# Scan: adding the older groups' sum to the next group's columns one token earlier

**Profile.** How to read it: one execution, slowest core, us unless ns; L and a number is a source line. 1 busy time by engine, 2 the same in 40 slices (tenths; PEclk the granted TensorE clock), 3 DMA queues, 4 the chain that set the end, 5 groups by cost and what they waited for, 6 DMA issues and landing times. The chain is left out here.

```text
span 1979.7 us, 39008 instructions
## 1 busy us (share of the span) xinstructions
PE 1831.8 (93%) x13655; PEld 1503.6 (76%) x13656; DVE 1271.3 (64%) x4643; ACT 820.2 (41%) x2233; POOL 279.4 (14%) x514
## 2 busy tenths in 40 slices
PE   8899998999998999999999998997982989999987
PEld 6567765777777998999999997775542877778854
DVE  7868776888884451122122154676797539999988
ACT  3433334666663111111111102874587434445578
POOL 2001112000001340000000064331000320001022
PEclk9999998999998999999999998998996989999999
DMA  6211112121113712332322121111000031111100
GB/s 235 91 56 43 48 49 86 44 86 44 44 44 103 255 49 83 90 89 86 90 87 87 27 63 55 47 47 65 2 0 0 7 102 36 37 39 40 25 14 31
DMA packets 142595, 124.98 MB, mean 63 GB/s; under 512 B 76896, under 2 KB 121704, under 8 KB 140648
## 3 DMA queue, kind: packets, MB, share of 16 engines
q1 hardware_dynamic: 131576, 107.65, 17.1%
q0 software_dynamic: 3072, 8.39, 1.3%
q10 hardware_dynamic: 7792, 6.95, 1.0%
HBM read 86.39 MB, written 36.63 MB: 62 GB/s over the span
## 5 line engine op out<-in xcount | busy, mean ns | idle before, releaser
L1797 ACT ACTIVATE me_sg<-me_ps_g 128x512 f32<-128x512 f32 x106 | 63.3, 597 | 484.1 <-PE me_ps_g L1662 484.1
L1837 DVE TENSOR_TENSOR me_h<-me_sg,me_ps_u 128x512 f32<-128x512 f32 x106 | 72.9, 687 | 272.6 <-PE me_ps_u L1662 272.6
L1293 ACT ACTIVATE ca_e<-ca_scored,ca_neg_max 128x256 f32<-128x256 f32 x256 | 126.5, 495 | 71.6 <-DVE ca_neg_max L1367 71.6
L1662 PE MATMUL me_ps_g<-me_x_turned,me_w 128*128 128x128 f32 x1184 | 144.7, 275 | 2.6 <-DVE me_x_turned L1857 2.6
L1662 PEld LDWEIGHTS me_ps_g<-me_x_turned,me_w 128*128 128x128 f32 x1184 | 140.6, 192 | 5.9 <-issue 4.3
L1662 PE MATMUL me_ps_u<-me_x_turned,me_w 128*128 128x128 f32 x1184 | 144.3, 275 | 0.0
L1662 PEld LDWEIGHTS me_ps_u<-me_x_turned,me_w 128*128 128x128 f32 x1184 | 138.2, 192 | 0.0
L1670 PE MATMUL me_ps_y<-me_w,me_h 128*128 128x256 f32 x592 | 133.9, 379 | 0.0
L3034 ACT ACTIVATE sc_y_all<-ss_v 128x16 f32<-128x16 f32 x256 | 60.9, 238 | 142.5 <-DVE ss_v L3131 100.5
L1670 PEld LDWEIGHTS me_ps_y<-me_w,me_h 128*128 128x128 f32 x592 | 109.6, 190 | 13.4
L1367 DVE CUSTOM_DVE_ANT_0 ca_scored<-ca_main,ca_mask_add 128x256 f32<-128x256 f32 x256 | 90.8, 421 | 28.6 <-PE ca_main L1236 28.6
(11 more groups left out here) (464 smaller groups left out, 4335.5 us busy)
## 6 DMA issues: line engine op xcount, KB each, us to landing
me_w<-in_L_ffn_w_e SPq DMA_DIRECT2D x24, 1024.0 KB, 8.1
ca_k_list<-kv_out SPq DMA_DIRECT2D x28, 256.0 KB, 2.3
ca_v_list<-kv_out SPq DMA_DIRECT2D x28, 256.0 KB, 2.3
sk_gb<-scan_g_band SPq DMA_DIRECT2D x14, 512.0 KB, 3.7
moe_x_list<-me_zeros SPq DMA_DIRECT2D x1, 5248.0 KB, 20.5
me_x_tile<-moe_x_list SPq DMA_DIRECT2D x152, 32.0 KB, 2.1
moe_y_list<-me_y ACTq DMA_DIRECT2D x37, 128.0 KB, 1.7
ca_kT<-ca_k_list SPq DMA_DIRECT2D x4, 1024.0 KB, 5.1
```

The costliest lines, as they stand in the source:

```text
L1293: nc.scalar.activation(e[:, g % 4, e_, it, :], scored[:, g % 2, e_, it, :], ACT.Exp, scale=-1.0, bias=neg_max[:, g % 2, n:n + 1], accum_ou ...
L1662: last = nc.tensor.matmul(ps[:, j * P:(j + 1) * P], w[:, n, kt, f:f + P], x[:, kt, :], start=(kt == 0), stop=(kt == KD - 1))
L1797: nc.scalar.activation(sg[:, c, :], ps_g[c][:, :], ACT.Silu).then_inc(done, 1)
L1837: nc.vector.tensor_tensor(h[:, c, :, :].rearrange("p j n -> p (j n)"), sg[:, c, :], ps_u[c][:, :], ALU.mult).then_inc(done[c], 1)
```

**Timings so far.**

| | us |
|---|---|
| median of 3 runs | 1981.89 (1979.24 to 1986.81) |
| profiled execution, its own time | 1981.4 |
| its span in the profile | 1979.7 |
| the scan's tokens, first to last | about 1618 to 1892 |
| VectorE busy from 1700 to 1750 us | 49.21 of 50 |
| TensorE busy from 1700 to 1750 us, granted clock | 46.77 of 50, 1.00 |
| ScalarE busy from 1700 to 1750 us | 21.21 of 50 |

**Task.**

```python
def step(W, x_t):
    pre = jnp.einsum('boi,bi->bo', W, x_t)
    y_t = jax.nn.sigmoid(pre)
    dW = jnp.einsum('bo,bi->boi', y_t, x_t) - (y_t ** 2)[..., None] * W
    W_new = W + lr * dW
    return (W_new, y_t)
_, m_traj = lax.scan(step, W_init, jnp.swapaxes(X, 0, 1))
```

**Patch.**

`far` and its addition move from the third token to the end of the second. `far` is computed with the decay up to the second token and added straight into `v`; the third token then decays and adds all five columns ahead of it in the ordinary way, and the special order of the third token goes. In `token`, the wait for `summed` moves from the fourth token's first decay to the third token's decay of the columns ahead. The square stays on VectorE.

```diff
-            def join_older(t, m, add, lft, left_done, first, old):
-                cols = slice(t + 1 + first, t + 1 + old)
+            def join_older(m, a_done):
+                ahead = slice(TG * (m + 1), TG * (m + 2))
...
-                rest_done = step(decayed(lft[:, :, first:old], t, v[:, :, cols], old - first))
-                dve.wait_ge(own, left_done)
-                nc.vector.tensor_tensor(v[:, :, t + 1:t + 1 + first], add[:, :, 0:first], lft[:, :, 0:first], ALU.add
-                                        ).then_inc(v_ready, 1)
-                n = 3 if m < SENT else 1
-                if n > 1:
-                    dve.wait_ge(yz_ready, t)
-                a_done = step(decayed(az[:, m % 2, :, 0:n], t, az[:, m % 2, :, 0:n], n))
-                dve.wait_ge(own, rest_done)
-                step(nc.vector.tensor_tensor(lft[:, :, first:old], lft[:, :, first:old], add[:, :, first:old], ALU.add))
-                if m > 0:
                     dve.wait_ge(acc_ready, m)
                 dve.wait_ge(own, a_done)
                 far_done = step(nc.vector.tensor_tensor(by_batch(far[:, :, :]), past,
                                                         by_batch(az[:, m % 2, :, 0:1]).broadcast_to([P, KD, B, TG]),
                                                         ALU.mult))
-                square(t + 1)
                 dve.wait_ge(own, far_done)
-                summed[0] = step(nc.vector.tensor_tensor(v[:, :, cols], lft[:, :, first:old], far[:, :, :], ALU.add))
+                summed[0] = step(nc.vector.tensor_tensor(v[:, :, ahead], v[:, :, ahead], far[:, :, :], ALU.add))
...
-                dve.wait_ge(own, max(nq_done[t], summed[0]))
+                dve.wait_ge(own, nq_done[t])
                 left_done = step(decayed(lft[:, :, 0:first], t, v[:, :, t + 1:t + 1 + first], first))
-                if i == 2 and m < NG - 1:
-                    join_older(t, m, add, lft, left_done, first, old)
-                    return
...
                 if old > first:
+                    if i == 2 and m < NG - 1:
+                        dve.wait_ge(own, summed[0])
                     left_done = step(decayed(lft[:, :, first:old], t, v[:, :, cols], old - first))
...
                 if t + 1 < S - 1:
                     square(t + 1)
+                if i == 1 and m < NG - 1:
+                    join_older(m, a_done)
```

**Estimate beforehand.** VectorE was taken to bound the scan. To 1981.9 us the prediction added 20.9 us, 13.9 for dependent pairs and 3 plus 4 for accumulator waits, giving about 2002 us, between 1989 and 2013.

**Effect.** Change in run time: +1.5%.

The changed kernel takes 2013.15 us (median of 4 runs, 2009.12 to 2013.28) against 1984.21 us: ratio 1.0148, 95% interval 1.0133 to 1.0163. It is slower by 29 us. The profiled execution has a span of 2011.3 us, 31.6 more than before. The kernel as a whole begins its scan a little earlier or later from run to run (its first square lay between 1616.6 and 1623.7 us in the runs of this study), so the scan is best measured by itself, from the start of the first square to the start of the last addition into `v`: 1619.45 to 1891.68 us before, 1621.41 to 1923.29 us after, 272.23 and 301.88 us. The whole loss, 29.65 us, lies there.

What follows compares the result with a forecast made beforehand.

Steps and rivals of the forecast that it cites:

- The dependent neighbours: VectorE: far and sum, and the third token's left and v, become adjacent; 0.11 us lost each, 63 times, 13.9 us.
- The second pair: VectorE, third token: left and v of 64 columns become dependent neighbours, losing 0.11 us more per group.
- The rival: VectorE scan: pairs lose only 0.05 us each, accumulator always in time, far's gap goes; about 1985 us; within 0.5% had 0.17.

Runs made afterwards that it cites:

- the front half behind: Changed kernel, but in eight groups TensorE's eight products for the front half of the rows stand behind the group's own products: 2007.16 us, ratio 1.0117.

**Why the prediction had the sign right and the size too small.**

A group is four tokens. Here `far` is VectorE's multiplication of TensorE's accumulator by the decay, the sum its addition into `v`, the square the operation that makes -lr y^2 of a token, and `z` the operation of a group with which VectorE sets off TensorE's products into the accumulator. The prediction added 20.9 us to 1981.9 (2002.8, of which it made 2002): 13.9 us for two pairs of dependent operations that become neighbours on VectorE, 7 us for waits for the accumulator. Measured were 29 us.

**The main cause is TensorE's accumulator, which far now asks for before it is there.** With far made from data that lie ready (the older groups' contribution left out of the result), and nothing else changed, the kernel took 1992.73 us instead of 2013.15, and the scan 281.94 us instead of 301.88: 19.9 of the 29.65 us lost. In most groups the accumulator comes no later than before. In an ordinary group with full-width products it is ready 2.36 us behind `z`, its products starting 1.62 us behind `z` as against 1.63 before; in six of the eight groups in which TensorE also turns the front half of the rows (the heavy groups) far starts as it becomes ready, 3.08 to 3.16 us behind `z`, against 3.08 to 3.17 us in the kernel before. What moved is the question: before, far came 3.0 us behind `z`; now it could start 2.2 us behind it. The slack of the old order was 0.6 us in such an ordinary group and none in the heavy ones, and the change moved the question by 0.8 us.

**The step that failed is the size of that term.** The prediction gave the accumulator 7 us: 0.1 us in half of the groups, and 0.5 us in each of the eight heavy groups. For the 0.1 us it let far start 0.14 us behind the square, where the trace of the kernel before has 0.10 or 0.11, so that the wait in the group that it read was 0.13 us and not 0.09; the 0.5 us was read from no row of the trace. The runs say 19.9 us. Taken group by group against the kernel without the wait, it has four parts:
- 6.3 us in 49 ordinary groups. Far is late in 46 of them, not in half: it mostly starts 0.17 to 0.26 us behind the square, against 0.10 or 0.11 us in every group when it waits for nothing.
- 5.5 us in six heavy groups, 0.9 us each, where the term counted 0.5.
- 4.9 us in three groups, two of them heavy, in which TensorE's granted clock stood at 0.50. Far came 3.29 to 4.15 us behind `z` there, and a sigmoid that stood behind a late copy of TensorE's result on ScalarE cost VectorE 1.4 us more. Some 3 of these 4.9 us go with the clock: with the wait kept and the pairs apart, the clock stayed at 1.00 and these groups took 2.9 us less beyond what the pairs explain.
- 3.2 us up to the scan's fifth `z`, in its first 27 us, where TensorE's granted clock stood at 0.50 for some 17 us, against 10 us in the kernel before.

The term had nothing for the last part, nor for the lower clock in the third.

**The dependent neighbours were right as a mechanism and too large as a term.** The prediction put 0.11 us each on two pairs, 13.9 us. In the changed kernel's trace both pairs do start 0.25 to 0.26 us apart. Without any wait for the accumulator a group took 4.41 us against 4.22, and the scan 9.7 us more than before. With the pairs apart as well it took 4.31 us: only 0.10 us per group, 5.7 us of the scan, is the loss of neighbours, and by the traces it is that of the pair far and sum, which start 0.25 us apart where an independent operation follows after 0.14. The second pair's 0.11 us was a step too many: it lies where VectorE would have waited for the sigmoid in any case, as the third token's square follows the sigmoid's end by 0.03 or 0.04 us with that pair as neighbours and with it apart. No run took that pair apart alone. That the new order as a whole cost 0.19 us a group, near the 0.22 of the forecast, is luck: 0.09 us of it is a term that the prediction did not have.

The Trainium skill, "Perfetto Trace Analysis", section "DVE / Act Engine Instruction", says that the end of such an instruction in a profile is the moment when memory has acknowledged all its bytes and the engine pushes its semaphore update, while the next one may already fetch once the arithmetic of the one ahead is done. The trace agrees: in the changed kernel the sum, which waits for far, starts 0.03 us behind far's end (1750.69 + 0.23, sum 1750.95), while in the kernel before the independent square started 0.14 us behind far's start, before far's end.

**That missing term:** counts and sizes of operations stayed, but work left the shade of a sigmoid. Before, 0.55 us of VectorE's work, far among it, lay between the third token's value and its square, of which the sigmoid between them takes 0.48 us in any case. Now far and its sum stand behind the second token's square, where VectorE has y already and everything that follows waits, and the shade is no longer filled. With the accumulator's waits and the neighbours both removed, a group took 4.31 us against 4.22, the kernel 1.0014 of the time before (1.0004 to 1.0023), and the scan 4.0 us more. The rows place it: ahead of that square 0.13 us are now lost, where the kernel before lost 0.05 us at the same place, between the addition ahead of far and far (0.19 us for 0.14). No run tested it by itself.

**The rival** had it that neighbours lose only 0.05 us, that the accumulator is always in time, and that the gap of 0.19 us ahead of far goes away, 1985 us in all. The first is refuted by the rows (0.25 us apart instead of 0.14), though its sum of 0.10 us for two pairs is what came back when they were put apart; the second by the 19.9 us that leaving out the wait gave back. The last held, as far then starts 0.10 us behind the square when nothing makes it wait.

**What to carry to other kernels.**

When an operation is moved forward on the engine that sets the time, measure not only that engine's order but the slack of every input: here the time from `z` to the accumulator (2.3 to 2.4 us, 3.1 us in the heavy groups) against the time at which the operation asks (3.0 us before, 2.2 after) would have given some 13 of the 20 us; the rest lay at the start of the scan and where TensorE's clock was lower. A list that shows hardly any wait says that slack is not negative, not how much there is. And an operation is cheapest where the engine would wait for another one; moved out of such a shade it costs its full pitch, though the count of operations stays.

**What the runs showed that was not expected.**

The granted clock of TensorE differed between the kernels, first at the start of the scan. Windows of 5 us, after the columns busy time (and count) of PE, PEld, DVE, ACT and POOL come the granted clock, the DMA share and GB/s; first the kernel before, then the changed one:

```profile
1622.00:1627.00 5.00, 2.65 (x12) 2.13 (x12) 4.93 (x39) 2.04 (x11) 0.00 (x0) 0.78 0.36 108
1627.00:1632.00 5.00, 4.00 (x17) 3.24 (x16) 4.40 (x34) 1.81 (x9) 0.00 (x0) 0.50 0.03 3
1632.00:1637.00 5.00, 5.00 (x27) 4.15 (x26) 3.26 (x26) 1.44 (x7) 0.00 (x0) 0.69 0.00 0
```

```profile
1622.00:1627.00 5.00, 1.43 (x12) 0.97 (x10) 4.86 (x37) 1.93 (x11) 0.00 (x0) 0.99 0.13 42
1627.00:1632.00 5.00, 3.23 (x13) 2.48 (x14) 4.53 (x34) 1.61 (x10) 0.00 (x0) 0.50 0.23 71
1632.00:1637.00 5.00, 5.00 (x21) 4.55 (x22) 3.60 (x27) 1.38 (x7) 0.00 (x0) 0.50 0.00 0
1637.00:1642.00 5.00, 5.00 (x21) 3.87 (x20) 2.35 (x17) 1.08 (x5) 0.00 (x0) 0.50 0.01 2
```

Both fall to 0.50, the lower of the two levels (1.2 of 2.4 GHz), after a stretch in which TensorE was partly idle; before, it is on its way up in the third window, after, it is still at 0.50 in the fourth. From 1618 to 1650 us the mean granted clock was 0.73 in the three kernels in which the early far waits for the accumulator and 0.84 in the three others, the kernel before among them. That the waits hold the clock down, and not the other way round, is argued and was not tested by itself.

The changed kernel's clock also fell to 0.50 three times later, for some 3.4 us each, at about 1784, 1818 and 1862 us. The kernel before, and the three without the wait or with the pairs apart or both, kept 1.00 from 1650 us to the end of the scan; with the front half behind it fell once, at about 1896 us. One window and rows of the first fall:

```profile
1784.00:1787.00 3.00, 3.00 (x15) 2.70 (x15) 2.93 (x24) 1.56 (x8) 0.97 (x3) 0.50 0.01 3
```

```profile
1783.70 2.76 PE L3185 MATMUL ss_idle<-ident 128*128 128x128 f32 x12
1786.39 1.06 PE L3213 MATMUL ss_ps_z<-ident,ss_z 128*32 128x128 f32 x4
...
1787.49 0.37 ACT L3043 ACTIVATE ss_zT<-ss_ps_z 32x256 f32<-32x256 f32 x1 [0.84 <-PE ss_ps_z L3213]
1787.89 0.24 ACT L3034 ACTIVATE sc_y_all<-ss_v 128x16 f32<-128x16 f32 x1
...
1788.16 0.19 DVE L3077 SCALAR_TENSOR_TENSOR ss_nq<-sc_y_all 128x16 f32<-128x16 f32 x1 [0.47 <-ACT sc_y_all L3034]
```

The 12 products into the unused bank took 2.76 us, against 1.60 us in the same group with the pairs apart. So TensorE came late to the next group's `z`, ScalarE's copy `zT` waited 0.84 us for it, and the sigmoid behind the copy made VectorE's square wait 0.47 us. What brings the clock down there is open: from 1780 to 1784 us TensorE was busy for 3.43 of 4.00 us, but with the pairs apart it was busy for 2.54 of 3.00 us in the same group and kept 1.00. Whether every execution of the changed kernel has these three falls is not known, as one was profiled.
